# A graph attention layer on one core: table blocks of 128 rows, node pairs in base 32, and another order of TensorE's work in a turn

## The edit

The blocks of `src_table` are stored and loaded as 128 rows instead of 125 (three rows of each hold filler that no matmul reads), pairs are packed in base 32 instead of 25 or 26, and TensorE's `turn` is reordered: the scores of the last turn are transposed behind `hidden_of(v, 1)`, and the next turn's tiles are turned ahead of the spreads.

```diff
+PAIR_BASE = 32
...
-    src_table = nc.dram_tensor("src_table", (NODES, WIN), BF16, kind="Internal").ap()
+    src_table = nc.dram_tensor("src_table", (PAIR_BASE * P, WIN), BF16, kind="Internal").ap()
...
-        accs = sb("accs", [LO, HI + 1, AUG])
+        accs = sb("accs", [LO, PAIR_BASE, AUG])
...
-        tab_split = eb("tab_split", [LO, HI, PARTS, H1], BF16)
+        tab_split = eb("tab_split", [P, HI, PARTS, H1], BF16)
...
-        window = [mb(f"window{par}", [LO, OCT, WIN], BF16) for par in range(2)]
+        window = [mb(f"window{par}", [P, OCT, WIN], BF16) for par in range(2)]
...
-        def pairs_of(engine, pairs, i, base):
+        def pairs_of(engine, pairs, i):
             at = []
             for k in range(QUAD):
-                two = engine.value_load(pairs[0:1, i * QUAD + k:i * QUAD + k + 1], min_val=0, max_val=base * base - 1)
-                at += [two % base, two // base]
+                two = engine.value_load(pairs[0:1, i * QUAD + k:i * QUAD + k + 1], min_val=0,
+                                        max_val=PAIR_BASE * PAIR_BASE - 1)
+                at += [two % PAIR_BASE, two // PAIR_BASE]
             return at
...
-            src_table_b = src_table.rearrange("(c p) f -> c p f", c=HI)
+            src_table_b = src_table.rearrange("(c p) f -> c p f", c=PAIR_BASE)
...
-                        t.matmul(o, onehot_T[i % TURNED][0:LO, k, :], window[par][:, k, part * H1:(part + 1) * H1],
+                        t.matmul(o, onehot_T[i % TURNED][0:LO, k, :], window[par][0:LO, k, part * H1:(part + 1) * H1],
...
                     hidden_of(v, 0)
                 if before:
                     shift_edges(v - 2)
+                if now:
+                    hidden_of(v, 1)
                 if last:
                     turn_scores(v - 1)
-                if now:
-                    hidden_of(v, 1)
+                if v + 1 < TURNS:
+                    turn_tiles(v + 1)
                 if last:
                     spread_scores(v - 1, 0)
                     spread_scores(v - 1, 1)
                 if now:
                     hidden_of(v, 2)
-                if v + 1 < TURNS:
-                    turn_tiles(v + 1)
                 if now:
                     hidden_of(v, 3)
```

More of the change, by code:

```diff
@@ L161, in gnn_kernel @@
         rstd = eb("rstd", [LO, HI])
-        hcT = [eb(f"hcT{s}", [AUG, LO]) for s in range(2)]
-        tab_rest = [eb(f"tab_rest{s}", [LO, H1]) for s in range(2)]
-        tab_split = eb("tab_split", [LO, HI, PARTS, H1], BF16)
+        hcT = [eb(f"hcT{s}", [AUG, P]) for s in range(2)]
+        tab_rest = [eb(f"tab_rest{s}", [P, H1]) for s in range(2)]
+        tab_split = eb("tab_split", [P, HI, PARTS, H1], BF16)
         tab_dst = eb("tab_dst", [LO, HI, TAB])
@@ L259, in gnn_kernel @@
         hcT_ps = [banks[2 + s][0:D, 0:LO] for s in range(2)]
-        tab_ps = [banks[4 + s][0:LO, 0:2 * H1 + GI] for s in range(2)]
+        tab_ps = [banks[4 + s][:, 0:2 * H1 + GI] for s in range(2)]
         tot_T_at = banks[1][0:HI, 32:33]
@@ L349, in _ @@
             load_edges(3)
-            src_table_v = src_table.rearrange("(c p) f -> p c f", c=HI)
+            src_table_v = src_table.rearrange("(c p) f -> p c f", c=PAIR_BASE)
             dst_table_v = dst_table.rearrange("(p c) f -> p c f", c=HI)
@@ L367, in load_entries @@
                 sp.dma_start(entries[:, at, :], sorted_v[:, at, :]).then_inc(entries_in[n], 16)
-            src_table_b = src_table.rearrange("(c p) f -> c p f", c=HI)
+            src_table_b = src_table.rearrange("(c p) f -> c p f", c=PAIR_BASE)
             def load_windows(i):
                 par = i % 2
-                at = pairs_of(sp, window_at, i, HI)
+                at = pairs_of(sp, window_at, i)
                 for k in range(OCT):
@@ L456, in keep_columns @@
                         act.wait_ge(tab_made, k - 1)
-                    s_.activation(hcT[k % 2][0:D, :], hcT_ps[k % 2], ACT.Copy).then_inc(hcT_ready, 1)
+                    s_.activation(hcT[k % 2][0:D, 0:LO], hcT_ps[k % 2], ACT.Copy).then_inc(hcT_ready, 1)
                 for k in columns:
@@ L461, in keep_columns @@
                     s_.activation(tab_split[:, k, 0, :], ps[:, 0:H1], ACT.Copy)
-                    s_.activation(tab_dst[:, k, 0:H1], ps[:, H1:2 * H1], ACT.Copy)
-                    s_.activation(gi[:, k, :], ps[:, 2 * H1:2 * H1 + GI], ACT.Copy).then_inc(tab_kept, 1)
+                    s_.activation(tab_dst[:, k, 0:H1], ps[0:LO, H1:2 * H1], ACT.Copy)
+                    s_.activation(gi[:, k, :], ps[0:LO, 2 * H1:2 * H1 + GI], ACT.Copy).then_inc(tab_kept, 1)
                 for k in columns:
@@ L537, in keep_accs @@
             def keep_accs(i):
-                at = pairs_of(act, owner_pairs, i, HI + 1)
+                at = pairs_of(act, owner_pairs, i)
                 for k in range(OCT):
@@ L769, in _ @@
             for s in range(2):
-                v.memset(hcT[s][D:D + 1, :], 1.0)
+                v.memset(hcT[s][:, :], 1.0)
             v.memset(accs[:, :, :], 0.0)
@@ L905, in map_tiles @@
                 st.mark(v.tensor_scalar(apart[:, 1:TILES], apart[:, 1:TILES], -APART, None, ALU.mult))
-                st.mark(v.scalar_tensor_tensor(out=owner_pairs[:, :], in0=owner[0:1, 1:TILES:2], scalar=float(HI + 1),
+                st.mark(v.scalar_tensor_tensor(out=owner_pairs[:, :], in0=owner[0:1, 1:TILES:2], scalar=float(PAIR_BASE),
                                                in1=owner[0:1, 0:TILES:2], op0=ALU.mult, op1=ALU.add))
                 st.link(v.tensor_scalar(row_at[:, :], owner[0:1, :], HI - 1.0, None, ALU.min))
-                v.scalar_tensor_tensor(out=window_at[:, :], in0=row_at[:, 1:TILES:2], scalar=float(HI),
+                v.scalar_tensor_tensor(out=window_at[:, :], in0=row_at[:, 1:TILES:2], scalar=float(PAIR_BASE),
                                        in1=row_at[:, 0:TILES:2], op0=ALU.mult, op1=ALU.add
```

## What the kernel has to compute

```python
h = jnp.maximum(layernorm(x), 0.0)              # x: (3125, 64); 53125 edges, edge rows of 16
lin_x = h @ W_lin.T + b_lin
feat = jnp.concatenate([h[src], edge_weights, h[dst]], axis=1)     # 144 wide
s = (relu(feat @ W_att1.T + b_att1) @ W_att2.T + b_att2)[:, 0]     # one score per edge
m = segment_max(s, src)
e = jnp.exp(s - m[src])
alpha = e / segment_sum(e, src)[src]
msg = segment_sum(alpha[:, None] * lin_x[dst], src)
r, z, n = gates(h @ W_ih.T + b_ih, msg @ W_hh.T + b_hh)            # GRU cell
new_h = (1.0 - z) * n + z * msg
out = x + where(degree > 0, new_h, h)
```

## Baseline

| what | value |
|---|---|
| median of 3 runs | 1379.2 us (1378.47 to 1380.59) |
| profiled execution, its own time and span | 1376.11 us, 1373.1 us |
| busy: PE, DVE, ACT, POOL | 644.9, 732.9, 392.9, 860.6 us |
| share of the chain of waits: POOL, PE, issue, DMA, SPq | 30%, 23%, 15%, 13%, 11% |
| PE idle before L660, for DMA window<-src_table | 93.8 us |
| PE idle before L671, for DVE score_parts L976 | 76.5 us, 55 times |
| L671 (one for each turn), first and last start | 608.7 and 1295.2 us |
| granted TensorE clock, DMA share, GB/s, 800 to 1000 us | 0.76, 0.54, 140 |
| scatter of the edges ends at about | 570.6 us |

### One profiled run, no edit

How to read it: one execution, slowest core, us unless ns; L and a number is a source line. 1 busy time by engine, 2 the same in 40 slices (tenths; PEclk the granted TensorE clock), 3 DMA queues, 4 the chain that set the end, 5 groups by cost and what they waited for, 6 DMA issues and landing times.

```text
span 1373.1 us, 21373 instructions
## 1 busy us (share of the span) xinstructions
PE 644.9 (47%) x5391; PEld 531.4 (39%) x5391; DVE 732.9 (53%) x2912; ACT 392.9 (29%) x1383; POOL 860.6 (63%) x866
## 2 busy tenths in 40 slices
PE   0222211200000000045777877778887878886744
PEld 0000000000000000035676776767776777775633
DVE  8833323222212210035777767777887777776724
ACT  0221111100000000012444444444554454444431
POOL 0777777777777777675665665666675766664001
PEclk9999999999999999977776677777787777787655
DMA  8211011010000000284554545555555555556000
GB/s 285 76 42 40 12 41 33 19 41 11 11 11 11 11 11 11 45 279 133 143 138 126 140 126 143 132 151 137 144 145 141 135 145 146 142 135 118 22 0 23
DMA packets 98782, 125.32 MB, mean 91 GB/s; under 512 B 16264, under 2 KB 82294, under 8 KB 97252
## 3 DMA queue, kind: packets, MB, share of 16 engines
q0 software_dynamic: 34432, 52.44, 18.2%
q1 hardware_dynamic: 63940, 68.59, 15.5%
q10 hardware_dynamic: 288, 2.93, 0.5%
HBM read 106.41 MB, written 17.48 MB: 90 GB/s over the span
## 4 chain that ended last, share of the span: by engine, by line
POOL 30%; PE 23%; issue 15%; DMA 13%; SPq 11%; DVE 5%; ACT 2%; ACTq 0%; DVEq 0%; POOLq 0%
POOL sorted_rows L404 30%; DMA window<-src_table 13%; SPq L375 7%; PE psum L660 6%; PE psum L663 5%; SPq L315 3%; PE psum L683 3%; PE psum L679 2%; PE psum L641 2%; PE psum L750 2%; PE psum L703 1%; DVE own L786 1%; PE psum L644 1%; PE psum L671 1%; ACT accs L543 1%
## 5 line engine op out<-in xcount | busy, mean ns | idle before, releaser
L418 POOL DMA_INDIRECT got<-dst_table,entries x440 | 439.6, 999 | 248.6 <-issue 131.8
L404 POOL DMA_INDIRECT sorted_rows<-pay,addr x416 | 414.9, 997 | 156.4 <-issue 126.5
L660 PE MATMUL psum<-window,onehot_T 125*128 125x144 bf16 x1320 | 199.5, 274 | 93.9 <-DMA window<-src_table 93.8
L641 PE MATMUL psum<-ident_b,onehot 128*126 128x128 bf16 x440 | 65.7, 301 | 285.9 <-DVE onehot L942 285.9
L663 PE MATMUL psum<-edge_w,feat_T 100*128 100x144 bf16 x1320 | 199.8, 273 | 0.0
L952 DVE TENSOR_TENSOR hidden<-psum,got 128x288 f32<-128x288 f32 x220 | 100.0, 454 | 157.6 <-PE psum L663 156.1
L641 PEld LDWEIGHTS psum<-ident_b,onehot 128*126 128x126 bf16 x440 | 57.6, 217 | 287.3 <-DVE onehot L942 287.3
L660 PEld LDWEIGHTS psum<-window,onehot_T 125*128 125x128 bf16 x1320 | 121.2, 119 | 108.7 <-DMA window<-src_table 97.6
L543 ACT ACTIVATE accs<-acc 125x65 f32 x440 | 113.4, 258 | 154.4 <-DVE acc L1039 78.0
L822 DVE TENSOR_TENSOR edge_rest<-edges,pay 128x256 f32<-128x256 f32 x26 | 11.0, 424 | 251.3 <-ACT pay L444 251.3
L663 PEld LDWEIGHTS psum<-edge_w,feat_T 100*128 100x128 bf16 x1320 | 134.0, 123 | 0.0
(11 more groups left out here) (166 smaller groups left out, 984.4 us busy)
## 6 DMA issues: line engine op xcount, KB each, us to landing
window<-src_table SPq DMA_DIRECT2D x440, 105.5 KB
got<-dst_table,entries POOLq DMA_INDIRECT x440
sorted_rows<-pay,addr POOLq DMA_INDIRECT x416, 2.1
entries<-sorted_rows SPq DMA_DIRECT2D x4, 1378.0 KB, 15.4
sorted_rows<-pad_rows SPq DMA_DIRECT2D x2, 1430.0 KB, 12.2
sorted_rows<-pad_rows ACTq DMA_DIRECT2D x2, 1430.0 KB, 12.4
src_table<-tab_split SPq DMA_DIRECT2D x5, 527.3 KB
dst_table<-tab_dst SPq DMA_DIRECT2D x5, 507.8 KB
```

The source lines that it names most:

```text
L404: g.indirect_dma_start(sorted_rows, bass.IndirectOffsetOnAxis(ap=addr[0:lanes, c * SPAN + k:c * SPAN + k + 1], axis=0), pay[s][0:lanes, k, ...
L418: g.indirect_dma_start(got[s][:, k, :], None, dst_table, bass.IndirectOffsetOnAxis(ap=entries[:, i * OCT + k, C_DST:C_DST + 1].bitcast(U32 ...
L641: t.transpose(onehot_ps[q][:, k % QUAD, :], onehot[i % TURNED][:, k, :], ident_b[:, :])
L660: t.matmul(o, onehot_T[i % TURNED][0:LO, k, :], window[par][:, k, part * H1:(part + 1) * H1], start=(part == 0), stop=False)
```

## Timing with the edit

The kernel now needs 2.3% more time.

The changed kernel takes 1412.76 us (1412.0 to 1416.04), against 1379.89 us beside it: the ratio is 1.0229 with an interval of 1.0192 to 1.0266. It is slower by 2.3%. The profiled execution's span went from 1373.1 to 1410.0 us.

What follows compares the result with a forecast made beforehand. Two alternating cycles were taken to bound the 55-turn edge loop: window loads and the turn itself. About 15 us at the start plus 32 over 53 turns gave 47, so 1332 us; the other side was 1411 us, faster 0.93.

Steps and rivals of the forecast that it cites:

- The windows: Edge loop's window loads: 128 rows move 2% more but spread over 16 DMA engines, so the window wait vanishes.
- The start: Start of the edge loop: turn 2 need not wait until 628.8 us for the third window; about 15 us gained.
- The wait that moves: TensorE's turn: the 1.38 us wait for split scores goes; TensorE reaches the next one-hots about 1.5 us early.
- The turn: One turn of the edge loop: 11.7 us without a window wait; forecast 11.7 to 12.2, say 11.9.
- a higher one as a further gain: TensorE: steadier work with a higher granted clock could give more than the forecast; no size given.
- 53 turns from 12.5 to 11.9, 32 us: Edge loop after the start: 53 turns shorten from 12.5 to 11.9 us each, giving 32 us.
- The rival that was named: Windows not much quicker, later spreads lengthen VectorE's part 0.8 us per turn: 42 us less 10, 1411 us; slower 0.05.

## Afterwards

### Why the prediction was wrong

**The main cause.** The change is slower because TensorE turns the next tiles ahead of the spreads. It gets there before VectorE has made the one-hots, waits about 1.5 us in the middle of each turn, and runs the loop at a granted clock of 0.60 instead of 0.76. With everything else of the change kept and only the tiles put back behind the hidden sums of pair 2, the kernel took 1290.1 us (ratio 0.9308 to before); with them ahead of the spreads it took 1412.8 (1.0229). With 12 unused matmuls of 128 columns put into that wait, and the order as changed, it took 1320.4 us (0.952) at a clock of 0.82.

**The windows (right).** The prediction said that loads of 128 rows would take the window wait away. It went from 93.8 to 6.4 us, and with the 128-row blocks and base 32 alone, TensorE's old order kept, the kernel took 1314.3 us, 5.0% under before. The Trainium skill, "DMA: Bandwidth & Descriptors", in the section on why a DMA increments its semaphore by 16, has a copy run on the largest number up to 16 that divides the slowest dimension of both its sides, here the rows, so on 5 engines for 125 rows and 16 for 128. The traces agree: eight loads that took 10.9 us (median), with the DMA engines about half busy, are in after 6.5 us at a DMA share near 0.9. The views do not tell the single engines apart, but the pages count 4895 more packets under 512 B, 11 for each of the 445 DMAs whose rows went from 125 to 128, as 16 in place of 5 would have it. Base 32 was not run by itself; the median issue of a load rose from 263 to 333 ns, and nothing waited for it.

**The start (right, slightly small).** It was put at 15 us because turn 2 would no longer wait for the third window; turn 2 begins 18.8 us earlier.

**The wait that moves (right in kind).** The prediction said that the 1.38 us before the score transpose would go and one of about 1.5 us before the one-hots would come. The trace has 1.45 us.

**The turn (the step that failed).** From this it put a turn at 11.7 to 12.2 us, "say 11.9". It measured 13.56. The figure of 11.7 was read off one turn of the old order without a window wait, and that was a good figure for the old order: with 128-row blocks in that order the turns average 11.68 us. It was wrong to carry it over to the new order with a few tenths added. The turn it was read off had a mean granted clock of 0.71, with its beginning and its end at the full level, and the prediction's sum had no term for a lower clock; it named only a higher one as a further gain. In the new order a turn run wholly at the lower level, half of full speed or 1.2 of 2.4 GHz, takes 14.9 us between two starts of the turned tiles (929.04 to 943.95 us), and one that is at the full level from 950.6 us on, 0.74 on average, takes 12.7 (943.95 to 956.63). The sum term "53 turns from 12.5 to 11.9, 32 us" should have been a loss of 56 us.

**How much is clock and how much is path.** The changed kernel with its wait filled by matmuls (1320.4 us) is still 2.1 points, some 29 us or 0.5 us a turn, slower than the kernel with the tiles at their old place (1290.1 us), although its clock is the higher one (0.82 against 0.77). That is an estimate of what the longer path through one-hots, tiles, spreads and maxima costs; the other 98 us of 127 came back with the clock. Making the one-hots early on VectorE, which removes the wait itself, gave 78 us back (1338.9 us, clock 0.67).

**The rival that was named.** The prediction had 1411 us as the way to the other side, by windows not quicker and 0.8 us more on VectorE in each turn. The time fits by chance: the windows were quicker, and the 0.8 us would have had to be more than twice as much against the 11.68 us of the old order (13.56 - 11.68 = 1.88 us).

**Why the two parts don't add.** The new order alone, on the kernel before, took 1432.6 us (1.034), 3.4% more; on the kernel with 128-row blocks the same order costs 7.3 points (0.9497 to 1.0229). Its turns of 13.6 to 13.8 us leave even the slow loads of 125 rows time to land, so the order that wastes time also wipes out what the windows had to gain: only 1.1 points of it are left, some 15 us (1.034 against 1.0229, each against its own runs of the kernel before).

**What stays open.** Why the clock is 0.60 in the new order and 0.77 in the old, although TensorE waits about 1.5 us at a time in both (from 632 to 1200 us 61.4 us in 41 waits for one-hots, against 76.3 us in 49 waits for split scores), was not settled. The same 12 matmuls placed where TensorE was busy anyway, with the wait left in, raised the clock to 0.74 and the time stayed at 1408.2 us, so the wait alone does not set it. The clock records show where it turned. Between 800 and 1000 us it fell six times in the change, each time 0.8 to 1.3 us after the wait for the one-hots had ended, while TensorE turned to the spreads, and it rose six times in about 15 turns, each time within the 16 matmuls of the sums. With the added matmuls in the busy place 13 of 14 falls still came within 1.5 us behind the wait, but the clock rose 14 times in about 15 turns. So the new order's low clock is a matter of turns in which it did not rise again; why it did not is not shown.

### What to carry to other kernels

Before moving work on an engine that runs in order, ask when each of its inputs is ready at the new place; a wait that is removed in one place and comes up in another is no gain, and what is put behind it is late too. When a turn's length is read from a trace, read the granted clock over that turn with it, and price the new order at more than one: here 12.7 us at 0.74 and 14.9 us at 0.50. Give a change's parts their own runs: here one part was worth 5.0%, another 1.9 points more, and a third took 9.2 points away.

### What the runs showed of the hardware

TensorE's granted clock moved a whole kernel by 7 points of the ratio, and added work that nobody reads made it quicker: 648 matmuls in the wait took the clock of the loop from 0.60 to 0.82 and the time from 1412.8 to 1320.4 us. Put where the engine was busy, the same matmuls took the clock to 0.74 and cost nothing net. The Trainium skill, "TensorE: Matmul & The Clock Gate", Part 1, says that half rate is the default and activity releases it; both runs agree with that. The busy share of the profile does not tell a slow loop from a quick one: TensorE is busy 173.8 of 200 us in the change, at a clock of 0.60, and 172.4 of 200 us with the tiles back at their old place, at 0.77.

Loads of 125 and of 128 rows differ in their bytes by 2.4% and in the time from the first of eight issues to the last landing by some 40% (medians of 10.9 and 6.5 us; 10.4 us for 125 rows in the new order of TensorE's work). The issue of one of the latter took 70 ns more on SyncE's queue (263 and 333 ns).
